# Moving VectorE operands to PSUM, one-hots to ScalarE and destination scores through DRAM in a four-layer graph network

### What is the reference?

```python
h = relu(layernorm(x)); x = x + gat(gat(h))          # two GAT convolutions, 64 hidden features
h = relu(layernorm(x)); x = x + transformer(h)       # 8 heads of 16, softmax over a node's edges
h = relu(layernorm(x)); x = x + max_messages(h)      # segment_max of linear messages, then an MLP
h = relu(layernorm(x)); x = x + mean(h)              # segment_sum of h[src] / count

def gat_conv(x, src, dst, W, a_src, a_dst, b):
    h = x @ W
    e = leaky_relu((h @ a_src)[src] + (h @ a_dst)[dst], 0.2)
    m = segment_max(e, dst); ex = exp(e - m[dst])
    s = segment_sum(ex, dst)
    return segment_sum((ex / (s[dst] + 1e-16))[:, None] * h[src], dst) + b
```

### What does the change do?

In the first node phase the scaling of the layer norm moves from VectorE to ScalarE (two of four tiles) and POOL (the other two). Both GAT node phases no longer spread the destination scores with matmuls: they store them to a DRAM row in five batches and read each batch back over all partitions, the last one at the start of the edge phase. The products of rows and weight vectors in the second node phase move to POOL. In the GAT edge phases the constant row of indices that the pick compares with is copied to PSUM once. In the transformer phase VectorE weighs the rows with the weights as they lie in PSUM; the copy of the weights that TensorE sums is a ring of six quads. The scale factors of a group move from VectorE to ScalarE in GAT and transformer phases. In the maximum and mean phases the one-hots move from VectorE (one comparison for a quad) to ScalarE (four absolute differences and one ReLU).

```diff
+    class DstScores:
...
+        def store(self, sp, batch):
+            turns = slice(batch * BATCH, (batch + 1) * BATCH)
+            move_rows(sp, dst_row.rearrange("(n p s) -> p n s", p=NT, s=WIDE)[:, turns, :], self.columns[:, turns, :], self.stored)
...
+    def load_dst_scores(sp, batch, semaphore):
+
+        nodes = slice(batch * BATCH * TURN, (batch + 1) * BATCH * TURN)
+        sp.dma_start(acc[:, 1, nodes], over_partitions(dst_row[nodes], P)).then_inc(semaphore, 16)
...
     # first node phase, ScalarE and POOL
+                    def scale(i):
+                        act.wait_ge(shift_ready, i + 1)
+
+                        wait(act, h_T_turned, i - 1)
+                        for s in BY_ACT:
+                            last = nc.scalar.activation(y[i % 2][:, s, :], x[i % 3][:, s, :], ACT.Identity,
+                                                        bias=shift[i % 2][:, s:s + 1], scale=rstd[i % 2][:, s:s + 1])
+                        last.then_inc(y_by_act, 1)
...
+                        for s in BY_POOL:
+                            last = nc.gpsimd.tensor_scalar(y[i % 2][:, s, :], x[i % 3][:, s, :], mean_var[i % 2][:, s, 0:1],
+                                                           rstd[i % 2][:, s:s + 1], ALU.subtract, ALU.mult)
+                        last.then_inc(y_by_pool, 1)
...
-                            nc.tensor.matmul(products_of(i % 2)[:, s, :], of_tile(h_T[i % 2], s), W["to_src"][:], start=True, stop=True)
-                        nc.tensor.matmul(dst_ps[i % 2][:, 0:TURN], W["to_dst"][:], h_T[i % 2][:], start=True, stop=True).then_inc(products, 1)
+                            last = nc.tensor.matmul(products_of(i % 2)[:, s, :], of_tile(h_T[i % 2], s), W["to_rows"][:], start=True, stop=True)
+                        last.then_inc(products, 1)
...
     # second node phase
-                    def turn_dst(n):
-                        pe.wait_ge(scores_ready, n + 1)
-
-                        wait(pe, dst_copied, n - 1)
-                        for s in range(WIDE):
-                            last = nc.tensor.matmul(of_tile(dst_ps[n % 2], s), spread(scores[n % 2][:, s:s + 1, 1], [0, P]), ident[0:NT, 0:NT],
-                                                    start=True, stop=True)
-                        last.then_inc(dst_turned, 1)
...
     # softmax of GAT and transformer
-        def dve_scales(self, dve, g):
-            dve.wait_ge(self.exps_ready, g + 1)
-
-            nc.vector.tensor_scalar(self.scales[:], self.pick_chunk, self.exps[:, P:P + 1], None, ALU.mult).then_inc(self.scales_ready, 1)
...
         def act_exp(self, act, g):
             act.wait_ge(self.shifted, g + 1)
             nc.scalar.activation(self.exps[:], self.expo[:], ACT.Exp).then_inc(self.exps_ready, 1)
+            act.wait_ge(self.exps_ready, g + 1)
+            nc.scalar.activation(self.scales[:], self.pick_chunk, ACT.Identity, scale=self.exps[:, P:P + 1]).then_inc(self.scales_ready, 1)
...
     # GAT edges
+            iota_ps = psum(ctx, "iota_ps", [P, BANK])[:, 0:P]
...
+                    load_dst_scores(sp, BATCHES - 1, dst_scores_in)
...
                         return nc.vector.scalar_tensor_tensor(
-                            picked[:, k % 2, :], iota, local[:, ds(c, 1)], acc[:, 1, ds(at, P)],
+                            picked[:, k % 2, :], iota_ps, local[:, ds(c, 1)], acc[:, 1, ds(at, P)],
                             ALU.is_equal, ALU.mult, accum_out=dst_score[slot][:, k:k + 1])
...
     # transformer edges
-                        w = weight[:, j * QUAD:(j + 1) * QUAD, :, :]
-                        nc.vector.tensor_tensor(v_rows, v_rows, w, ALU.mult).then_inc(v_weighted, 1)
+                        w = sm.edge_weights()[:, j * QUAD * HEADS:(j + 1) * QUAD * HEADS]
+                        nc.vector.tensor_tensor(v_rows, v_rows, spread(w, [HEADS, QUAD], [0, HD], [1, HEADS]), ALU.mult).then_inc(v_weighted, 1)
...
-                        wait(act, summed, g * PAIRS - QUAD // PAIR)
+                        wait(act, summed, (g - 1) * PAIRS + (2 * QUADS - WEIGHTS) * (QUAD // PAIR))
                         nc.scalar.activation(sm.rescale[slot][:], sm.chunk_scales(), ACT.Copy)
-                        copy_weights(g, slot, 0).then_inc(sm.weights_ready, 1)
+                        copy_weights(g).then_inc(sm.weights_ready, 1)
...
+                                wait(pe, v_weighted, g * QUADS)
                                 sm.pe_by_edge(pe, g)
...
     # maximum and mean edges
-    def one_hots(out_, at):
-
-        return nc.vector.tensor_tensor(out_, spread(iota, [0, QUAD], [1, P]), spread(at, [1, QUAD], [0, P]), ALU.is_equal)
+    def one_hots(act, out_, at, distance, quads):
+
+        for n in range(QUAD):
+            last = nc.scalar.activation(out_[:, n, :], iota, ACT.Abs, bias=at[:, n:n + 1], scale=-1.0)
+        last.then_inc(distance, 1)
+        act.wait_ge(distance, quads)
+        return nc.scalar.activation(out_[:], out_[:], ACT.Relu, bias=1.0, scale=-1.0)
```

More of the change, by code:

```diff
@@ L203, in build @@
     table1 = dram("table1", (N, ROW1))
+    dst_row = dram("dst_row", (N,))
     x1 = dram("x1", (N, C_IN))
@@ L315, in of_tile, with __init__, load, after_turn @@
         return columns[:, s:TURN:WIDE]
+    BATCH = 5
+    assert N // TURN % BATCH == 0
+    BATCHES = N // TURN // BATCH
+    class DstScores:
+        def __init__(self, ctx, columns):
+            self.columns = columns
+            self.stored, self.spread_in = (sem(ctx, n) for n in ("dst_stored", "dst_spread_in"))
+        def store(self, sp, batch):
+            turns = slice(batch * BATCH, (batch + 1) * BATCH)
+            move_rows(sp, dst_row.rearrange("(n p s) -> p n s", p=NT, s=WIDE)[:, turns, :], self.columns[:, turns, :], self.stored)
+        def load(self, sp, batch):
+            sp.wait_ge(self.stored, ROWS_MOVED * (batch + 1))
+            load_dst_scores(sp, batch, self.spread_in)
+        def after_turn(self, sp, n):
+            if n >= 0 and n % BATCH == BATCH - 1:
+                self.store(sp, n // BATCH)
+            if n >= BATCH and n % BATCH == 1:
+                self.load(sp, n // BATCH - 1)
+        def finish(self, sp):
+            sp.wait_ge(self.stored, ROWS_MOVED * BATCHES)
+            sp.wait_ge(self.spread_in, 16 * (BATCHES - 1))
+    def load_dst_scores(sp, batch, semaphore):
+        nodes = slice(batch * BATCH * TURN, (batch + 1) * BATCH * TURN)
+        sp.dma_start(acc[:, 1, nodes], over_partitions(dst_row[nodes], P)).then_inc(semaphore, 16)
     def prepare_and_first():
@@ L337, in prepare_and_first @@
             rstd = [sbuf(ctx, f"rstd{n}", [NT, WIDE]) for n in range(2)]
+            shift = [sbuf(ctx, f"shift{n}", [NT, WIDE]) for n in range(2)]
+            dst_scores = DstScores(ctx, sbuf(ctx, "dst_columns", [NT, TURNS, WIDE]))
             h_T = [sbuf(ctx, f"h_T{n}", [C_IN, TURN]) for n in range(2)]
@@ L471, in statistics @@
                         dve.wait_ge(stats_ready, i + 1)
+                        wait(dve, y_by_pool, i - 1)
                         for s in range(WIDE):
@@ L474, in statistics, with factors @@
                         last.then_inc(var_ready, 1)
[L476 removed]
+                    def factors(i):
                         dve.wait_ge(std_ready, i + 1)
                         nc.vector.reciprocal(rstd[i % 2][:], std[i % 2][:]).then_inc(rstd_ready, 1)
[L480 removed]
                         dve.wait_ge(rstd_ready, i + 1)
[L482 to L485 removed]
+                        wait(dve, y_by_act, i - 1)
+                        nc.vector.scalar_tensor_tensor(shift[i % 2][:], mean_var[i % 2][:, :, 0], -1.0, rstd[i % 2][:],
+                                                       ALU.mult, ALU.mult).then_inc(shift_ready, 1)
                     done = [0]
@@ L564, in _ @@
                             copy_products(i - 2)
+                @block.gpsimd
+                def _(pool):
+                    for i in range(TURNS):
+                        pool.wait_ge(rstd_ready, i + 1)
+                        wait(pool, h_T_turned, i - 1)
+                        for s in BY_POOL:
+                            last = nc.gpsimd.tensor_scalar(y[i % 2][:, s, :], x[i % 3][:, s, :], mean_var[i % 2][:, s, 0:1],
+                                                           rstd[i % 2][:, s:s + 1], ALU.subtract, ALU.mult)
+                        last.then_inc(y_by_pool, 1)
                 @block.tensor
@@ L620, in nodes_second @@
             parts = buffers("parts", 2, NT, WIDE, 2, HID)
-            scores = buffers("scores", 2, NT, WIDE, 2)
+            scores = sbuf(ctx, "scores", [NT, 2, TURNS, WIDE])
+            dst_scores = DstScores(ctx, scores[:, 1, :, :])
             w_T_ps = psum(ctx, "w_T_ps", [C_IN, HID])
             to_scores_ps = psum(ctx, "to_scores_ps", [NT, 2, HID])
-            sums_ps, dst_ps = ([psum(ctx, f"{n}{m}", [P, BANK]) for m in range(2)] for n in ("sums_ps", "dst_ps"))
```

(76 more changed lines are left out.)

92 lines of the change are left out of this document (47 added, 45 removed).

### What did one profiled run look like?

One profiled execution on the slowest core, in us unless ns is written; L12 is line 12 of the kernel. 1 busy time (PEld: TensorE's weight loads), 2 busy tenths in 40 slices (PEclk: granted clock), 3 DMA queues, 4 the chain that ended last, 5 costly groups with the idle time before them and its releaser, 6 DMA issues. The chain is left out here.

```text
span 13356.1 us, 153793 instructions
## 1 busy us (share of the span) xinstructions
PE 7425.6 (56%) x35404; PEld 5505.2 (41%) x35404; DVE 7161.4 (54%) x26041; ACT 4316.9 (32%) x11172; POOL 8359.9 (63%) x8474
## 2 busy tenths in 40 slices
PE   4333333433333336667676769577777774555555
PEld 3232332333323335566666666345444542222223
DVE  5555555555555555566666667445454564444444
ACT  3444444534444445444444446011111120000000
POOL 3666666556666664566666653666666646666665
PEclk6555555555555556899988989667777776666666
DMA  3111111111111113444444442233333331111112
GB/s 66 27 27 27 27 28 27 25 38 27 27 27 27 27 27 97 141 136 135 136 137 136 137 119 91 88 94 91 94 91 94 91 94 47 47 47 46 47 47 57
DMA packets 752821, 932.23 MB, mean 70 GB/s; under 512 B 259332, under 2 KB 542804, under 8 KB 738463
## 3 DMA queue, kind: packets, MB, share of 16 engines
q0 software_dynamic: 292864, 549.20, 18.0%
q1 hardware_dynamic: 459056, 373.19, 9.2%
HBM read 848.33 MB, written 88.62 MB: 70 GB/s over the span
## 5 line engine op out<-in xcount | busy, mean ns | idle before, releaser
L1186 POOL DMA_INDIRECT rows<-table,src_idx x3328 | 3273.0, 983 | 1912.4 <-issue 1092.4
L1186 POOL DMA_INDIRECT rows<-kv_rows,src_idx x1664 | 1624.7, 976 | 931.0 <-issue 396.3
L1186 POOL DMA_INDIRECT rows<-zs_rows,src_idx x1664 | 1631.4, 980 | 775.8 <-issue 478.5
L1186 POOL DMA_INDIRECT rows<-h_rows,src_idx x1664 | 1631.8, 981 | 752.2 <-issue 481.4
L1373 PE MATMUL window<-hot,rows 128*66 128x128 f32 x6656 | 1663.5, 423 | 709.5 <-issue 448.6
L1283 DVE SCALAR_TENSOR_TENSOR acc<-acc,rescale,window 66x128 f32 x3328 | 1131.9, 340 | 1237.6 <-remote 965.5
L1373 PEld LDWEIGHTS window<-hot,rows 128*66 128x66 f32 x6656 | 1284.4, 225 | 828.9 <-issue 508.9
L1348 ACT ACTIVATE hot<-hot,weight,minus 128x128 f32<-128x128 f32 x3328 | 1369.7, 482 | 690.8 <-remote 407.1
L1261 DVE SCALAR_TENSOR_TENSOR picked<-consts,local,acc 128x128 f32<-128x128 f32 x3328 | 1144.0, 344 | 401.9 <-issue 387.6
L2413 PE MATMUL window<-hot,rows 128*128 128x128 f32 x3328 | 686.6, 342 | 1047.5 <-issue 661.1
L2413 PEld LDWEIGHTS window<-hot,rows 128*128 128x128 f32 x3328 | 557.9, 240 | 1531.4 <-issue 1494.9
(11 more groups left out here) (229 smaller groups left out, 13514.9 us busy)
## 6 DMA issues: line engine op xcount, KB each, us to landing
q_win<-q_rows SPq DMA_DIRECT2D x1664, 64.0 KB
start<-start_row SPq DMA_DIRECT2D x104, 1024.0 KB
rows<-table,src_idx POOLq DMA_INDIRECT x3328
rows<-kv_rows,src_idx POOLq DMA_INDIRECT x1664
rows<-zs_rows,src_idx POOLq DMA_INDIRECT x1664
rows<-h_rows,src_idx POOLq DMA_INDIRECT x1664
seg_start<-start_row SPq DMA_DIRECT2D x208, 64.0 KB
h_T<-h_T SPq DMA_DIRECT2D x50, 250.0 KB, 3.2
```

Of the source, the lines that this page charges most:

```text
L1186: pool.indirect_dma_start(out=self.rows[slot][:, k, :], out_offset=None, in_=table[:, :], in_offset=bass.IndirectOffsetOnAxis(ap=src_idx[: ...
```

### How fast was the old version?

| what | value |
|---|---|
| time, median of 3 runs | 13,352.23 us (13,342.05 to 13,367.52) |
| time of the profiled execution | 13,357.91 us |
| its span in the trace | 13,356.1 us |
| mean granted TensorE clock | 0.676 of full speed |
| busy TensorE matmul / weight load | 7,425.6 us (56%) / 5,505.2 us (41%) |
| busy VectorE | 7,161.4 us (54%) |
| busy ScalarE | 4,316.9 us (32%) |
| busy POOL | 8,359.9 us (63%) |

### Did it help?

Run time stayed within half a per cent, down by 0.16%.

The changed kernel took 13,327.89 us in the median (13,316.05 to 13,340.31), against 13,352.13 us for the kernel before in the same rounds: a ratio of 0.9984, 95% interval 0.9978 to 0.9990. The time fell by 24 us, 0.16%, where 222 us were predicted. The profiled execution has a span of 13,329.3 us at a mean granted clock of 0.677 (before: 13,356.1 us and 0.676).

What follows compares the result with a forecast made beforehand. The prediction took POOL's gather queue to pace the five edge stages, nine tenths of the span. Savings of 55 + 50 + 45 + 50 + 30 - 10 = 220 us gave 13,130 us, between 12,920 and 13,330.

Steps and rivals of the forecast that it cites:

- Gathers shorten to 0.94 us once VectorE's instructions with two SBUF operands are gone: Edge stages: gathers averaging 976 to 981 ns fall back to 0.94 us, gaining up to some 65 us a stage.
- Shorter gathers are worth 55, 50 and 45 us in the mean, maximum and transformer stages, as the gather queue on POOL is the steady worker: Three edge stages: POOL's gathers, 2,060 us of each stage, set the pace; savings of 55, 50 and 45 us.
- 25 us in each GAT stage: Both GAT edge stages: 25 us less each, as POOL still waits there for the chain of scores and sums.
- The transformer stage, whose weights also wait less for sums: Transformer edge stage: 45 us less, from shorter gathers and from weights that wait less for sums.
- 15 us less in each of the first two node phases, 5 us back for reading the last batch: Node phases: dropping the matmuls that spread destination scores saves 15 us each; reading the last batch back returns 5 each.
- The other side: 1 us more per group from the longer ScalarE chain: GAT and transformer stages, 104 groups each: longer chain, later sums, no POOL gain would give 13,660 us; slower had chance 0.09.

### Why was the prediction wrong: gathers got shorter, but their own time did not pace the stages?

**The main cause.** The prediction took POOL's gather queue as the worker that paces the five edge stages, and a shorter gather as a shorter stage. The gathers did get shorter, from 976 to 983 ns to 946 to 948 ns, and the time they gave up came back as waiting: in the transformer, maximum and mean stages together the gathers' busy time fell by 163 us and POOL's idle time before them rose by 194 us. What the mean stage follows is something that each gather instruction costs beside POOL's time, about 1.4 us of the stage for each. Three measurements show it. With a memset after each gather of the GAT and mean stages POOL needed 0.14 us more for each gather, some 700 us in all, and the kernel took 13,329.05 us instead of 13,327.89 us. With every second gather of the mean stage left out, and all sums, one-hots and adds kept, that stage fell from 2,374 to 1,226 us. With 64 rows in each gather instead of 128 it did not move. So POOL's own time is free in the GAT and mean stages as long as gathers stand no more than about 1.4 us apart, and at 1.25 us apart 35 ns off each could bring nothing. For the transformer and maximum stages no gather was changed alone; there the trade of busy for idle time in the traces is the evidence.

**How the wait comes about.** In the mean stage of the changed kernel gathers go out 1.25 us apart, and TensorE falls behind: once in each group a quad's eight matmuls, 1.16 us when nothing is in the way, spread over some 10 us, one in 2.1 us. VectorE begins to add a quad's sums a median 16.9 us after their end in the trace; with every second gather left out it is 6.9 us, and no quad is spread out so. The rows are not what TensorE waits for, as they lie in SBUF a median 39 us before it starts on them. Sums then free the gather buffers late, POOL runs out of them once in each group and stops for some 3 us, and TensorE catches up. Gathers that are 35 ns faster only reach that stop sooner.

Which part of the chip holds TensorE and its signals up was not found. The sums' own work is not it, since with the matmuls and adds of the edge counts left out the mean stage lost about 30 us, and with every window matmul made twice it gained about 24 us. Three things stay untested: a price for each packet of a gather, whose number half the rows did not change; more than four one-hot and PSUM buffers between TensorE and the engines that wait for its sums; and a part played by the profiler's recording, as every run here has a trace. The Trainium skill, "Perfetto Trace Analysis", section "Tensor Engine Instruction (MATMUL, LD_WEIGHTS)", says that the end of a matmul in the trace is an estimate and that the semaphore update is pushed only once PSUM has acknowledged the data. That leaves room for some delay; in the trace of the kernel without the counts, two engines went on 17.9 us after the sum that they waited for had ended, at a place where gathers were issued without a pause.

**Step by step.**

- *Gathers shorten to 0.94 us once VectorE's instructions with two SBUF operands are gone.* Right: the mean stage's longest gather went from 1,618 to 966 ns, its mean from 981 to 946 ns. The Trainium skill, "SBUF — State Buffer", section "SBUF: two separate sides", has the rule that fits: a VectorE operation with two SBUF inputs and a GpSimd operation that reads SBUF lock each other out for a whole instruction. The trace of the kernel before agrees in that all 154 gathers of the mean stage that took over 1.0 us overlapped such a comparison. Held up was the gather, though, even where it came first: one that started 0.02 us before a comparison took 1.51 us, against 0.94 us for its neighbours, and the comparison kept its 0.67 us.
- *Shorter gathers are worth 55, 50 and 45 us in the mean, maximum and transformer stages, as the gather queue on POOL is the steady worker.* This is the step that failed: the stages changed by +4, +5 and +21 us. The size of the saving at POOL was right (58, 58 and 48 us less busy), its place on the path was not. What would have told it ahead: a steady queue at 1.25 us per gather needs 2,080 us for 1,664, the stages take 2,370 us and more, and POOL's waits for sums were put down to a late chain instead of asking why TensorE, busy half the time, was late at all.
- *25 us in each GAT stage.* The stages fell by 18 and 36 us, 54 in all where 50 were predicted, but most likely not for the reason given: with a memset behind each gather, which put the gathers 1.39 us apart, they stayed at 2,421 and 2,420 us. The agreement is luck. Another edit of the change in these stages (the row of indices in PSUM, the scale factors on ScalarE) is the likelier source; none was tried alone.
- *The transformer stage, whose weights also wait less for sums.* It is 21 us longer, the same in three traces of the changed loop (2,572 to 2,574 us against 2,551 us in the one before); four more traces of it, taken when every stage ran longer, have 2,629 to 2,640 us. What makes it so was not tried and stays open.
- *15 us less in each of the first two node phases, 5 us back for reading the last batch.* The second fell by 10 us. The first rose by 14 us. Its two windows, before and after:

```profile
0.00:152.00 152.00, 101.31 (x392) 78.05 (x392) 83.02 (x390) 40.63 (x101) 0.20 (x4) 0.81 0.51 96
```

```profile
0.00:167.00 167.00, 79.50 (x342) 72.07 (x342) 60.45 (x315) 51.84 (x152) 47.83 (x55) 1.00 0.59 119
```

  TensorE and VectorE have 22 us less to do each, but no engine is full, and the phase moves more bytes (119 against 96 GB/s): the read-backs of the score row go over all 128 partitions. VectorE's wait for its input rose from 40.8 to 58.3 us, and TensorE's for the scaled tile from 38.4 us (then VectorE's work) to 63.0 us (now ScalarE's). Whether the read-backs push the loads back, or the scaling is slower where it went, was not tried.
- *The other side: 1 us more per group from the longer ScalarE chain.* It did not come. A GAT group went from some 23.6 to 23.4 us, a transformer group from 24.5 to 24.7 us (stage lengths by 104 groups).

Of the range, 12,920 to 13,330 us, the result sits at the very end: the direction was right, and the size, 24 us for 222, was that of a change which misses the pace of the stages. That the total fell at all comes from the two GAT stages (54 us) and from the stretches between and after the stages (18 us), against 31 us lost in the other three edge stages and 14 us in the first node phase; to land inside the range that way was luck.

### What carries over to other kernels?

A queue that looks steady and waits a little in every round is not yet the pace: ask what it waits for, and whether making it faster only makes it wait longer. The cheapest test is to make the supposed pacer slower; here some 700 us of extra time on POOL, from a memset behind each gather, cost nothing, and that says more than any sum of busy times. Where one-row-per-partition gathers feed matmuls as in the mean stage here, look at the number of gather instructions before their length: the mean stage halved with their number and ignored their rows.

### What did the runs show of the hardware that was not expected?

- With indirect DMAs issued 1.25 us apart, TensorE's matmuls came one in 2.1 us for spells of 10 us, with no wait named, and VectorE took up finished sums a median 16.9 us late by the trace (6.9 us with every second gather left out). Once the last gather was out, quads ran at 2.04 us each.
- The long-run price of an indirect DMA was about 1.4 us of the stage (in the mean stage 1.38 us from halving their number, 22.84 / 16 = 1.43 us as the kernel stands), the same with 64 or 128 rows, though POOL was busy for only 0.90 to 0.95 us of it. What is used up for that time remains unknown.
- A small POOL instruction between two gathers is partly free: a 128x16 memset of 0.13 us went wholly into the 0.30 us gap, and one of 128x192 (0.28 us) moved the next gather by 0.14 us.
